# The constant of the score mask read from unused PSUM columns in place of SBUF

### What does this kernel compute?

```python
x = layernorm(x + attn(x, w_qkv, w_out))            # FFT mixing with a cumulative sum over tokens

q, k, v = heads(x @ W_q + b_q), heads(ctx @ W_k + b_k), heads(ctx @ W_v + b_v)   # 16 heads of 32, 77 keys
scores = einsum('bhqd,bhkd->bhqk', q, k) / sqrt(32)
scores = where(mask == 0, -1000000.0, scores)        # mask: batch x 512 x 77, int32, the same for all heads
attn = softmax(scores)
x = layernorm(x + merge(einsum('bhqk,bhkd->bhqd', attn, v)) @ W_o + b_o)

x = layernorm(x + x @ int4(kernel) + bias + (x @ a) @ b)
```

### What was edited?

The tensor `masked` in SBUF goes. In its place stand two areas of 77 columns in PSUM, columns 320 to 396 of banks 0 and 2 of the scores; the copy for half h reads the area in the first of the two banks that it writes. There are two fills at the start of the block in place of one, and TensorE waits for both ahead of its first scores.

```diff
-        hidden, masked = sb("hidden", [P, NT, KEYS], I32), sb("masked", [P, KEYS])
+        hidden = sb("hidden", [P, NT, KEYS], I32)
         score_ps = ps("score_ps", [P, GROUPS, 512])
+
+        masked = [score_ps[:, 2 * h, GK + 12:GK + 12 + KEYS] for h in range(2)]
...
             s = Shared(0, False, True, True)
+            pe.wait_ge(masked_set, 2)
             score(0, s, 0, 0)
...
-            nc.vector.memset(masked[:], MASKED).then_inc(masked_set, 1)
-            dve.wait_ge(masked_set, 1)
+            for half in masked:
+                nc.vector.memset(half, MASKED).then_inc(masked_set, 1)
+            dve.wait_ge(masked_set, 2)
...
                 nc.vector.copy_predicated(s4, hidden[:, t, :].unsqueeze(1).unsqueeze(1).to_broadcast(shape),
-                                          masked[:].unsqueeze(1).unsqueeze(1).to_broadcast(shape)).then_inc(hid, 1)
+                                          masked[h].unsqueeze(1).unsqueeze(1).to_broadcast(shape)).then_inc(hid, 1)
```

### What does the profiler show before the change?

How to read it: one execution, slowest core, us unless ns; L and a number is a source line. 1 busy time by engine, 2 the same in 40 slices (tenths; PEclk the granted TensorE clock), 3 DMA queues, 4 the chain that set the end, 5 groups by cost and what they waited for, 6 DMA issues and landing times.

```text
span 939.4 us, 14604 instructions
## 1 busy us (share of the span) xinstructions
PE 885.9 (94%) x4284; PEld 733.5 (78%) x4284; DVE 669.9 (71%) x1132; ACT 369.5 (39%) x1403; POOL 373.9 (40%) x338
## 2 busy tenths in 40 slices
PE   5798999999999999999689999999999999999887
PEld 4683887888888888888578887888888888888675
DVE  3364467666666657567667978889788897988957
ACT  4152221212121111111487556665556655566611
POOL 2000364434353443315337544345343454434523
PEclk9897999999999999999789999999999999999999
DMA  6971710322314020104513140321403213030021
GB/s 184 283 203 48 177 45 34 102 66 70 95 39 134 22 68 23 67 24 143 180 23 101 30 136 11 97 67 32 132 11 94 67 44 119 12 93 19 18 79 45
DMA packets 85962, 76.02 MB, mean 81 GB/s; under 512 B 39895, under 2 KB 58583, under 8 KB 85919
## 3 DMA queue, kind: packets, MB, share of 16 engines
q1 hardware_dynamic: 85919, 75.49, 27.3%
HBM read 52.60 MB, written 22.87 MB: 80 GB/s over the span
## 4 chain that ended last, share of the span: by engine, by line
PE 37%; DVE 6%; ACT 5%; issue 2%; DVEq 0%; POOLq 0%; POOL 0%; ACTq 0%
PE shared_ps L130 28%; ACT probs L1410 4%; PE shared_ps L1204 3%; PE score_ps L130 3%; DVE score_ps L1715 2%; PE shared_ps L1166 1%; PE shared_ps L1237 1%; DVE top_s L1720 1%; ACT xT_hi L1423 1%; DVE xT_lo L1681 1%; DVE xT_lo L1673 1%; ACT qT_hi L1398 1%; DVE x_and_res L1761 0%; DVE pT_lo L1700 0%; DVE y L1739 0%
## 5 line engine op out<-in xcount | busy, mean ns | idle before, releaser
L1410 ACT ACTIVATE probs<-score_ps,top_s 128x77 f32<-128x77 f32 x512 | 158.8, 356 | 37.9 <-DVE top_s L1720 37.9
L1410 ACT ACTIVATION_READ_ACCUMULATOR probs<-score_ps,top_s 128x1 f32 x512 | 122.3, 239 | 0.0
L1559 POOL TENSOR_TENSOR probs<-probs,per_total 128x616 f32<-128x616 f32 x64 | 82.2, 1300 | 63.9 <-DVE per_total L1727 63.8
L1552 POOL TENSOR_TENSOR rstd<-ve,half_power 128x1 f32<-128x1 f32 x64 | 41.7, 652 | 153.4 <-DVE ve L1750 153.3
L1715 DVE COPY_PREDICATED score_ps<-hidden,masked 128x616 f32<-128x616 int32 x64 | 68.3, 1068 | 10.8 <-PE score_ps L130 10.5
L100 POOL TENSOR_TENSOR xT_lo<-x_tok,xT_hi 128x512 fp32r<-128x512 f32 x28 | 38.0, 1360 | 88.0 <-ACT xT_hi L96 88.0
L729 ACT ACTIVATE qT_hi<-vals 128x512 fp32r<-128x512 f32 x32 | 19.3, 628 | 119.1 <-POOL vals L776 103.8
L776 POOL TENSOR_TENSOR vals<-qs_prod 128x512 f32<-128x512 f32 x32 | 40.9, 1291 | 62.7 <-DVE qs_prod L862 62.7
L1417 ACT ACTIVATE pT_hi<-shared_ps 128x512 fp32r<-128x512 f32 (+1 forms) x96 | 47.7, 541 | 41.9 <-PE shared_ps L1204 41.6
L722 ACT ACTIVATE v_sb<-v_ps 128x512 f32<-128x512 f32 x32 | 18.9, 594 | 106.8 <-PE v_ps L130 106.8
L761 POOL TENSOR_TENSOR mix_rstd<-mix_ve,half_power 128x1 f32<-128x1 f32 x32 | 21.9, 686 | 94.3 <-DVE mix_ve L881 94.3
(11 more groups left out here) (210 smaller groups left out, 2641.4 us busy)
## 6 DMA issues: line engine op xcount, KB each, us to landing
x_tok<-in_x SPq DMA_DIRECT2D x32, 256.0 KB, 4.6
x_res<-in_x SPq DMA_DIRECT2D x8, 1024.0 KB, 7.3
x_between<-mix_x SPq DMA_DIRECT2D x32, 256.0 KB, 2.0
x<-x_between SPq DMA_DIRECT2D x8, 1024.0 KB, 5.6
x_tok<-x_between SPq DMA_DIRECT2D x8, 1024.0 KB, 5.7
out<-y_out SPq DMA_DIRECT2D x32, 256.0 KB, 2.0
wqkv_sb<-in_w_qkv SPq DMA_DIRECT2D x16, 192.0 KB, 5.6
keys_split<-w_q_hi SPq DMA_DIRECT2D x8, 154.0 KB, 5.3
```

What stands on the lines that cost most here:

```text
L1410: nc.scalar.activation(probs[:, t % 2, j * KEYS:(j + 1) * KEYS], score_ps[:, g, k * KEYS:(k + 1) * KEYS], ACT.Exp, bias=top[:, t % 2, j:j ...
L1552: nc.gpsimd.tensor_tensor(rstd[:, n:n + 1], ve[:, n:n + 1], half_power[:], ALU.pow).then_inc(rstd_ready, 1)
L1559: nc.gpsimd.tensor_tensor(p, p, per_total[:, t % 2, h * heads:(h + 1) * heads].unsqueeze(2) .to_broadcast([P, heads, KEYS]), ALU.mult).the ...
```

### How fast was the old version?

| | |
|---|---|
| time before, median of 3 | 943.35 us |
| time of the profiled execution | 941.81 us |
| its span | 939.4 us |
| PE (TensorE matmul) busy | 885.9 us, 94% |
| DVE (VectorE) busy | 669.9 us, 71% |
| ACT (ScalarE) busy | 369.5 us, 39% |
| POOL (GpSimd) busy | 373.9 us, 40% |
| the 64 predicated copies on DVE | 68.3 us, mean 1068 ns |

### What was predicted before the run?

TensorE was taken to set the attention stage's pace, busy 78.23 of 80 us. Gains of 3 us at the end and 1.5 in the steady part, less 0.5, took 943.35 to 939.4 us, with 934.5 to 944 at 8 in 10.

### Faster or slower?

Run time stayed within half a per cent, down by 0.43%.

The changed kernel took 937.7 us against 942.31 us of the kernel before, medians of 11 runs each. The ratio is 0.9957, with a 95% interval of 0.9938 to 0.9977: 4 us less (2 to 6). Run again beside other runs of before, it gave 0.9962 (0.9949 to 0.9975).

What follows compares the result with a forecast made beforehand.

Steps and rivals of the forecast that it cites:

- 17 us above the short form: Over the attention stage's 64 predicated copies, about 17 us lie above the short form of about 0.8 us per copy.
- such a conflict needs two SBUF sources: Copies beside GpSimd tensor operations conflict over SBUF only with two SBUF sources; with one they fall to about 0.8 us.
- Most of it is hidden: In the attention stage, most of the 17 us is hidden; VectorE's savings count only where TensorE waits for it.
- The steady part, 1.5 us forecast: Of TensorE's 5.8 us of waits between 520 and 840 us, perhaps 1.5 go.
- The end, 3 us forecast: On the last batch's chain, three long copies of 1.94, 1.82 and 1.83 us lose 1.0 each, giving 3 us.
- The setup, forecast as small and coming once: The change's two extra setup instructions are small and come once; no size in us was given.
- The other side: Copies reading and writing one PSUM bank cost 0.4 us more each, giving 948 us; slower by over 0.5% had 0.09.

### Why was the prediction right, and where it missed?

The forecast was 939.4 us with a range of 934.5 to 944, and an outcome within 0.5% as the likeliest. Measured were 937.7 us and a ratio of 0.9957. Time and range held. One term was too large, and one was put at next to nothing and was not. The forecast 4 us agree with the timed 4.0 and 3.6 better than the terms do, which come to 2.1 us in the traces: the exact hit is in part luck.

**The main cause.** With both sources in SBUF, the predicated copy and a GpSimd operation that ran beside it held each other up. With the constant in PSUM they do not. All 64 copies take 781 to 805 ns, where before they took 781 to 1930, and together 50.9 us in place of 68.3; the forecast had 17 us above the short form. The conflict is with GpSimd: when GpSimd's bias add alone was cut to one column, the unchanged copy beside it fell from 1.85 to 0.80 us. The forecast had read this from the rows, and for the copy it was right. That such a conflict needs two SBUF sources is too narrow: operations with one SBUF source and an SBUF output were held up too, as told below.

The Trainium skill, in "SBUF — State Buffer", section "Who interferes with whom", states that a VectorE instruction with two SBUF inputs contends with a GpSimd instruction that reads SBUF. The traces agree: a copy took 1.82 us beside GpSimd's scaling when it read the constant from SBUF and 0.81 when it did not.

**Most of it is hidden: right.** VectorE gave back 15.8 us of busy time and the kernel 4 us. TensorE is busy for over 98% of the steady part (227.96 of 232.09 us in four batches before).

**The steady part, 1.5 us forecast: right in size.** The forecast said that "perhaps 1.5" of TensorE's 5.8 us of waits go, without a reason for that share. The waits for one of two low parts, 1.5 us, went, and the 4.3 for the other stayed. A batch fell from 58.02 to 57.71 us, and the five between the first and the last copies concerned from 290.20 to 288.87 us in one profile of the changed kernel and 288.71 in another: 1.3 to 1.5 us. One copy of eight makes it, that of tile 0, half 0, in front of a low part for which TensorE waits. With only that copy reading PSUM the batch took 57.67 us, although GpSimd's square roots were held up to 1.11 us as before. With only the other seven reading PSUM it took 57.97, within 0.05 us of before, with every root at 0.55. Of the 1.05 us by which the copy became shorter, 0.3 arrive: the low part then waits 0.72 us for ScalarE.

**The end, 3 us forecast: mis-sized.** It measured 2.1 us (91.65 to 89.54). The forecast took the excess of three long copies that stood on the chain, 1.0 us each, as passed on whole. The first of them is the same tile 0, half 0 copy as in every other batch, and it too passes on 0.3 us: with that copy alone changed, the end took 91.35 us. The other two pass on about 1.8 us: with the other seven copies of each batch changed, the end took 91.4 us, of which 1.56 are a lower granted clock over 12 matmuls.

**The setup, forecast as small and coming once: this step failed.** The two fills take 0.12 us each. TensorE, which waits for both, starts its first score matmul 0.2 us later behind GpSimd's first clear. And the second fill puts the first mask's computation 0.1 us later into GpSimd's first clear, and it then took 2.53 us in place of 1.30, behind both clears. The first copy came 2.64 us after the first score matmul and not 1.50. With the clears held back until the mask was made, the mask took 0.32 us and the copy came 1.29 us after. Together the first copy is 1.3 us later (3.01 us after the start of GpSimd's first clear and not 1.69). How much of this reaches the end is not settled: the kernel with late clears was at 0.9951, the changed one at 0.9957 and 0.9962, and the intervals overlap.

**The other side.** The fear was that a copy which reads and writes one PSUM bank would cost 0.4 us more. It took 0.79 us in the median, against 0.81 of before. Nothing of it came. (The 948 us put to it were not worked out: 0.4 us on the 16 copies of two batches are 6.4 us, which gives 949.8.)

**The sum.** In the two first profiles the stretches sum to 1.3 us in the steady part and 2.1 at the end, less 1.3 at the start: 2.1 us, the difference of the two spans (939.4 and 937.3). The timed gain was 4.0 and 3.6 us in two sets of runs (intervals 2.2 to 5.8 and 2.4 to 4.8). The remaining 1.5 to 1.9 us are open; the granted clock, told of below, moves a single execution by as much. With GpSimd's clears held back, which takes the late start out of both kernels, the old kernel stood at 0.9992 of its own time and the changed one at 0.9951. That is a ratio between the two of 0.9959 or 3.9 us, give or take 2. Their traces gave 1.6 us in the steady part and 2.0 at the end, which agrees with it. Ahead of the steady part these two traces differ by 1.3 us the other way (97.4 us in the old kernel, 98.7 in the changed one), where the clock fell once in the one and twice in the other; this again is of the size of a term.

### What carries over to other kernels?

Look at the spread of an instruction's duration, not at its mean: the copy took 0.8 us at some of its places and 1.9 at others, and the timeline of the other engines at the long ones named what held it up. If a VectorE operation with two SBUF sources is long only beside GpSimd, try moving a small constant source into columns of PSUM that nothing else uses; here that ended it, for both engines. Count such a gain only by the instruction that stands before a wait of the limiting engine, and only until the next wait behind it takes over; and see what else an instruction added at a block's start pushes into another engine's work.

### What did the runs show of the hardware?

VectorE operations with one SBUF source and an SBUF output were held up too. The normalisation of 128x512 (`y_out`) took 1.02 us beside GpSimd's bias adds, before and after the change, and 0.54 where these had one column. The mask (128x308 int32) takes 0.31 us alone. Beside GpSimd's clears it took 1.30, 1.31 and 1.08 us in some kernels and 2.53, 2.53 and 2.40 in others. It began 0.25, 0.25 and 0.47 us into the first clear in the short cases and 0.35, 0.34 and 0.48 in the long ones, so the offset alone does not decide whether it gets in between two GpSimd instructions. The changed kernel was long in both of its profiles. The Trainium skill, in the same section of "SBUF — State Buffer", names `tensor_scalar` among the operations that can enter 2-port modes and can then contend with GpSimd; the trace agrees that the mask, a `tensor_scalar`, is held up, by 0.31 us alone and 2.53 beside the clears.

GpSimd pays as well: its square root of one column took 0.55 us, and 1.11 when a copy with two SBUF sources was running. With the constant in PSUM none of the 64 exceeded 0.56.

The granted clock of TensorE fell to the lower of its two levels (1.2 against 2.4 GHz) at one of two places in the last 60 us, at both or at neither. A run of 12 matmuls took 3.0 or 4.6 us, and one of 36 took 8.4 or 10.0 us. In the 10 us ahead of the first place TensorE had been busy for 7.84 us in a profile where the clock fell, and for 7.85 in one where it did not. In eight profiles the first place was slow in four and the second in four, one profile having both and one neither, whatever the change. At 1.6 us each they are as large as a term of this sum, so the end of one profile is compared with another only after they are counted. The same holds at the start of attention. Between 475 and 485 us the mean granted clock was 1.00 in two of the eight profiles and 0.76 to 0.83 in the other six, and the stretch from the first copy to the first copy of the next batch took 40.0 and 40.9 us in the two, and 41.3 to 42.1 in the six.
